# Re-ordering the step loops of four phases of a graph-network kernel: sort and filter, first edge layer, second propagation round, edge attention

## The chip, the cores and the metric

The kernel runs on one core of one Trainium2 chip. The metric is the device time of one execution in microseconds (us); lower is better. Five engines work side by side: TensorE (PE in the profile, its weight loads PEld), VectorE (DVE), ScalarE (ACT), GpSimd (POOL) and SyncE (SP). Each works through its own list of instructions in order, and they meet at semaphores: an instruction that waits holds back all that stands behind it on its engine.

## The reference, cut to what matters

A graph of 50000 nodes with 256 features and 25000 edges, sorted by destination, goes through four layers, each followed by `x = layernorm(x + layer(x))`:

```python
# layer 0: filter network on the edges, product with the source's features, sum per destination
W = (ssp(e_ji_basis @ fw1.T + fb1) @ fw2.T + fb2) * C[:, None]
agg = segment_sum((x @ w1.T)[src] * W, dst)
out = ssp(agg @ w2.T + b2) @ w3.T + b3
# layer 1: three rounds of propagation, each normalised
for _ in range(3):
    h = l2_normalize(segment_sum(vals[:, None] * h[col], row)); acc = acc + h
# layer 2: attention with 4 heads and a loop of each node to itself
alpha = exp(e - segment_max(e, dst)[dst]) / denom[dst]
out = relu(segment_sum(h[src] * alpha, dst) + bias)
# layer 3: attention with 8 heads, without the loop
```

## The kernel before, in words

The edges are padded to 25600 = 200 tiles of 128, worked on in `GROUPS` = 50 groups of four tiles (`K4`). The nodes are 98 groups (`NG`) of 512 rows. The kernel is a row of phases with a barrier between them: setup; `sort_and_filter`; index and boundary tables; `message_layer` (first edge layer); `propagation_round` 1, 2 and 3; `node_pass_two`; `attention_two`; `attention_three`.

Inside a phase every engine runs its own loop, written with the helper `weave`. An entry of it is `(lag, count, every, base, function)`: in iteration b the engine does the function for group b - lag, and the entries of one iteration are done in the order in which the list names them. So the order of an engine's list, and the lags, are set by hand. What keeps the engines together are the semaphore waits in each function (`wait_ge(s("name"), n)`), and the number of buffers behind `t.slot(n)`.

`sort_and_filter` sorts the edges by destination and by source, in two passes each (`d0`, `s0`, `s1`, `d1`; eight bits a pass). In each step VectorE marks the digits (`mark`) and reads the places out of the ranks (`positions`), TensorE ranks (`rank_step`), and GpSimd sends four tiles of rows with indirect DMAs (`send`, L788). Beside it run two streams: `EdgeFilter` (`ef`, in passes s0 and s1), the filter network on the edges: `turn`, `copy`, `hidden`, `softplus_act`, `softplus_dve`, `filters`, `add_bias`, `store`; and `NodeStart` (`n1`, in d0, s1 and d1), the first layernorm of all nodes: `load` (SP, L901), `statistics` (L913 and after), `scale`, `shift_rows`, `apply`, `store`. The node stream has four buffers; its load waits for the apply of four groups back.

`message_layer`: GpSimd gathers the source's and the destination's rows (eight indirect DMAs a step, L1130) and scatters the results seven steps later (four, L1139). TensorE turns the rows (`turn`, L1171), multiplies (`features`, L1179), sums runs of one destination (`runs`, L1210), and does the two output products (`first_out`, L1188, `second_out`, L1198). `runs` and `second_out` write the same PSUM tile `ps_a`: `second_out` of group t waits for the running update `carry_on` (VectorE, L1279) of group t+1, and `runs` of group t+2 for VectorE's `finish` (L1315) of group t. ScalarE does `softplus` in four instructions (L1245 to L1252) and writes the gather's indices (`places`, L1225).

`propagation_round` 2 finds, beside its sum, where each source's row lies: TensorE `rows` (L1439), ScalarE `finder.copy` (L1448), VectorE `mark` (L1456), TensorE `look` (L1466, 16 products), VectorE `pick` (L1474 to L1481), ScalarE `places` (L1632), then GpSimd gathers (four, L1526). The sum is VectorE `masks` (L1681), TensorE `inside` (L1601), ScalarE `totals` (L1647), VectorE `squares` (L1689), ScalarE `scale` (L1652 to L1659).

`attention_two` has twelve indirect DMAs a step (L1989, L1998). VectorE does `edge_scores`, `scans` (maximum of each run, L2145 and L2148), `subtract_max`, `messages` (L2181), `masks`, `own_loop`, `finish`, `shift`, `carry_in`. TensorE turns the scores for the scans (`scores_across`, L2020, into the PSUM tile `ps_max`), turns the maxima back (`maxima_back`), and sums (`inside`, `across`). ScalarE does `exp_fall` (L2078), which waits for `scans`, and `exp_prob` (L2082), for which `messages` waits.

## Time and profile before

| what | value |
|---|---|
| median of 3 runs | 7026.24 us (6998.19 to 7033.41) |
| the profiled execution's own time | 7007.67 us |
| its span, first to last instruction | 7005.9 us |
| granted TensorE clock, mean of the span | 0.73 of full speed |
| busy: PE, DVE, ACT, POOL | 63%, 67%, 42%, 60% |
| bytes moved by DMA | 999.08 MB, mean 143 GB/s |

The shares of busy time are averages over phases with different limits, so they say little by themselves. The kernel is read phase by phase: how long one step of a loop takes, how much of it each engine needs for its own instructions, and what ended each engine's idle time. A wait is written `A <- B`: A stood idle until B. "issue" is time in which an engine waited for nothing that the profile shows. The tool's figures of busy time leave out the issuing of DMAs by SP, but an indirect DMA that GpSimd issues counts as busy time of GpSimd.

### The profile page before, as it was taken

To read this page: it belongs to the slowest core of one execution; us is meant where nothing else is said; L and a number is where in the kernel's file an instruction comes from. 1 tells how busy PE (TensorE), PEld (TensorE's weight loads), DVE (VectorE), ACT (ScalarE), POOL (GpSimd) and SP (SyncE) were. 2 spreads that over 40 slices of the span, in tenths; PEclk is the share of its full clock that TensorE was granted. 3 is DMA by queue.
4 is the path that set the end of the run, shared out by engine and by line. 5 is a ranking of instruction groups with operands and counts; after the bars stand their busy time and mean duration, and the time that the engine had idled before them with its cause. 6 is when DMAs were issued, how large, how long until landed. Compare 5 with 4: busy or idle time off the path is not lost. (4 is left out here: it accounts for less than half of the span.)

```text
span 7005.9 us, 85506 instructions
## 1 busy us (share of the span) xinstructions
PE 4428.5 (63%) x17854; PEld 2899.6 (41%) x17854; DVE 4670.3 (67%) x15966; ACT 2953.6 (42%) x7609; POOL 4226.9 (60%) x3928
## 2 busy tenths in 40 slices
PE   5469674326888866566422238777756666568886
PEld 3347452115666644444211124444434333334443
DVE  7768775655666657555433338888868888857776
ACT  1236363322333326333322237777734444534443
POOL 3667364546777757543488854544466666577775
PEclk7779897557888878766655557887765555588886
DMA  2442347774333327433466647666654444233332
GB/s 72 128 73 67 75 126 181 255 215 125 122 118 119 123 68 244 134 101 98 128 143 143 144 121 264 261 257 260 260 204 121 125 124 124 83 103 109 108 108 70
DMA packets 762312, 999.08 MB, mean 143 GB/s; under 512 B 353702, under 2 KB 561776, under 8 KB 749437
## 3 DMA queue, kind: packets, MB, share of 16 engines
q1 hardware_dynamic: 581916, 647.65, 29.4%
q0 software_dynamic: 180064, 348.06, 18.1%
q14 instruction: 252, 2.06, 0.1%
q8 instruction: 80, 1.31, 0.1%
...
## 5 line engine op out<-in xcount | busy, mean ns | idle before, releaser
L1601 PE MATMUL l_acc<-l_x,l_same 128*128 128x256 f32 x1200 | 487.4, 576 | 736.6 <-DMA l_x<-h_rows,l_at 480.3
L1601 PEld LDWEIGHTS l_acc<-l_x,l_same 128*128 128x128 f32 x1200 | 333.8, 292 | 855.7 <-issue 400.7
L1526 POOL DMA_INDIRECT l_x<-h_rows,l_at x400 | 436.3, 1091 | 345.1 <-ACT l_at L1632 231.1
L1935 PE MATMUL n_prod<-wg,n_xT 128*128 128x264 f32 x1568 | 619.8, 533 | 0.0
L1860 POOL TENSOR_SCALAR n_h<-n_rec 128x1024 f32<-128x1024 f32 x98 | 275.2, 2808 | 523.5 <-ACT n_rec L1884 427.3
L760 PE MATMUL so_rank<-so_hot,ltri 128*128 128x256 bf16 x800 | 272.3, 340 | 469.1 <-DVE so_hot L658 463.9
L552 DVE BATCH_NORM_STATS2 n_stats<-n_x 128x6 f32<-128x256 f32 x1176 | 412.7, 413 | 44.1 <-DMA n_x<-a_rows 36.5
L1198 PE MATMUL l_pa<-w3T,l_soft 128*128 128x256 f32 x800 | 299.1, 554 | 167.8 <-DVE l_soft L1266 167.8
L1935 PEld LDWEIGHTS n_prod<-wg,n_xT 128*128 128x128 f32 x1568 | 352.1, 248 | 114.7 <-issue 33.6
L1130 POOL DMA_INDIRECT l_xs<-x_in,l_at x200 | 274.6, 1373 | 141.4 <-ACT l_at L1225 83.8
L1536 POOL DMA_INDIRECT a_rows<-l_h,l_at_last x200 | 320.0, 1600 | 60.9 <-issue 60.6
L788 POOL DMA_INDIRECT d_sorted<-so_rows,so_at x200 | 217.9, 1089 | 221.2 <-DVE so_at L719 151.6
L1689 DVE SCALAR_TENSOR_TENSOR l_square<-l_total 128x256 f32<-128x256 f32 x600 | 218.9, 418 | 191.9 <-ACT l_total L1647 191.9
L1647 ACT ACTIVATE l_total<-l_acc 128x1024 f32<-128x1024 f32 x150 | 152.1, 1014 | 443.5 <-PE l_acc L1601 443.4
L788 POOL DMA_INDIRECT s_sorted<-so_rows,so_at x200 | 207.1, 1035 | 204.9 <-DVE so_at L719 136.5
L1989 POOL DMA_INDIRECT l_xs<-x_rows,l_at x200 | 211.4, 1057 | 194.5 <-issue 186.7
L1198 PEld LDWEIGHTS l_pa<-w3T,l_soft 128*128 128x128 f32 x800 | 228.3, 292 | 238.8 <-issue 118.5
L760 PEld LDWEIGHTS so_rank<-so_hot,ltri 128*128 128x128 bf16 x800 | 95.0, 119 | 535.1 <-DVE so_hot L658 480.2
L1659 ACT ACTIVATE l_h<-l_total,l_rn 128x256 f32<-128x256 f32 x600 | 255.6, 496 | 126.7 <-DMA a_rows<-l_h,l_at_last 123.3
L788 POOL DMA_INDIRECT d_half_sorted<-so_rows,so_at x200 | 204.4, 1022 | 171.6 <-DVE so_at L719 114.4
L618 ACT ACTIVATE n_y<-n_x,n_off,n_rs 128x256 f32<-128x256 f32 x392 | 203.1, 588 | 244.3 <-DVE n_off L610 244.3
L2020 PE MATMUL l_ps_max<-ident,l_esc 128*4 128x128 f32 x400 | 91.8, 408 | 319.2 <-DVE l_run_max L2145 275.3
...
## 6 DMA issues: line engine op xcount, KB each, us to landing
...
h_rows<-l_h SPq DMA_DIRECT2D x100, 512.0 KB, 3.4
l_old<-h_rows SPq DMA_DIRECT2D x100, 512.0 KB, 5.2
...
```

The lines of the kernel that those rows point to most:

```text
L552: last = dve.bn_stats(stats[:, k, :], x[:, k, :])
L760: pe.matmul(out, c.ltri[:, :], sh.hot2[:, t.slot(2) * K4 + k, :], start=True, stop=False)
L788: pool.indirect_dma_start(self.out_dram[:, :], bass.IndirectOffsetOnAxis(ap=self.shared.at[:, u, k:k + 1], axis=0), self.shared.rows[:, u, ...
L1130: pool.indirect_dma_start(to[:, k, :], None, a["x"][:, :], bass.IndirectOffsetOnAxis(ap=at[:, u, kind, k:k + 1], axis=0)).then_inc(got, 16)
L1198: last = pe.matmul(tiles_of(ps_a)[:, k, :], soft[:, o, k * P:(k + 1) * P], c.w3T[:, o, :], start=(o == 0), stop=(o == 1))
L1526: pool.indirect_dma_start(x[:, u, k, :], None, table[:, :], bass.IndirectOffsetOnAxis(ap=at[:, u, k:k + 1], axis=0), bounds_check=rows - 1 ...
L1536: pool.indirect_dma_start(c.a_dram[:, :], bass.IndirectOffsetOnAxis(ap=at_last[:, u, k:k + 1], axis=0), h[:, u, k, :], None, bounds_check= ...
L1601: last = pe.matmul(acc[:, t.slot(accs), k, :], same[:, t.slot(4), k, :], x[:, t.slot(4), k, :], start=True, stop=True)
L1659: last = act.activation(h[:, v, k, :], total[:, v, k, :], ACT.Copy, scale=rn[:, u, k:k + 1])
L1689: last = dve.scalar_tensor_tensor(out=square[:, k, :], in0=total[:, t.slot(4), k, :], scalar=1.0, in1=total[:, t.slot(4), k, :], op0=ALU.m ...
L1860: pool.tensor_scalar(h[:, u, :, :], rec[:, t.slot(6), :, HALF:HALF + D], 0.0, None, ALU.max).then_inc(s("relu"), 1)
L1935: last = pe.matmul(prod[:, k, 0:HALF], xT[:, u, f, k * P:(k + 1) * P], c.wg[:, f, :], start=False, stop=(f == 1))
```

## The change

Nothing that is computed changes. In four phases the lists of `weave` get another order or other lags; one buffer grows in the sort, and one PSUM tile in the attention.

Sort and filter: `ef.hidden` and `ef.softplus_act` go one step later (lag 1), `ef.filters` and `ef.softplus_dve` to lag 2, `ef.add_bias` to 3, `ef.store` to 4; `pre` and `log` get four buffers. `n1.statistics` and `n1.scale` go to lag 1, `n1.shift_rows`, `n1.apply` and `n1.store` to lag 2, while `n1.load` stays at 0.

```diff
-        self.pre, self.log, self.soft = (sb(m, [P, 2, 2, 256]) for m in ("pre", "log", "soft"))
+        self.pre, self.log, self.soft = (sb(m, [P, n, 2, 256]) for m, n in (("pre", 4), ("log", 4), ("soft", 2)))
...
-        if not t.early(2):
-            act.wait_ge(s("soft"), t.g - 1)
+        if not t.early(4):
+            act.wait_ge(s("soft"), t.g - 3)
...
-                      node(p, 1, lambda t: n1.store(sp, t)) + unit(p, 3, lambda t: ef.store(sp, t)))
+                      node(p, 2, lambda t: n1.store(sp, t)) + unit(p, 4, lambda t: ef.store(sp, t)))
...
-                      unit(p, 1, lambda t: ef.softplus_dve(dve, t)) + unit(p, 2, lambda t: ef.add_bias(dve, t)) +
-                      node(p, 1, lambda t: n1.shift_rows(dve, t)) + node(p, 0, lambda t: n1.statistics(dve, t)))
+                      unit(p, 2, lambda t: ef.softplus_dve(dve, t)) + unit(p, 3, lambda t: ef.add_bias(dve, t)) +
+                      node(p, 2, lambda t: n1.shift_rows(dve, t)) + node(p, 1, lambda t: n1.statistics(dve, t)))
...
-                      unit(p, 0, lambda t: ef.hidden(pe, t)) + unit(p, 1, lambda t: ef.filters(pe, t)))
+                      unit(p, 1, lambda t: ef.hidden(pe, t)) + unit(p, 2, lambda t: ef.filters(pe, t)))
...
-                    weave(act, unit(p, 0, lambda t: ef.copy(act, t)) + node(p, 1, lambda t: n1.apply(act, t)) +
-                          node(p, 0, lambda t: n1.scale(act, t)) + unit(p, 0, lambda t: ef.softplus_act(act, t)))
+                    weave(act, unit(p, 0, lambda t: ef.copy(act, t)) + node(p, 2, lambda t: n1.apply(act, t)) +
+                          node(p, 1, lambda t: n1.scale(act, t)) + unit(p, 1, lambda t: ef.softplus_act(act, t)))
```

First edge layer (TensorE, ScalarE, VectorE):

```diff
-            weave(pe, [(1, GROUPS, 1, 0, features), (3, GROUPS, 1, 0, second_out), (0, GROUPS, 1, 0, turn),
-                       (2, GROUPS, 1, 0, first_out), (1, GROUPS, 1, 0, runs)])
+            weave(pe, [(1, GROUPS, 1, 0, features), (2, GROUPS, 1, 0, first_out), (3, GROUPS, 1, 0, second_out),
+                       (0, GROUPS, 1, 0, turn), (1, GROUPS, 1, 0, runs)])
...
-            weave(act, [(0, GROUPS, 1, 0, places), (6, GROUPS, 1, 0, places_last),
-                        (2, GROUPS, 1, 0, copies), (5, GROUPS, 1, 0, scale), (4, GROUPS, 1, 0, softplus)])
+            weave(act, [(0, GROUPS, 1, 0, places), (4, GROUPS, 1, 0, softplus), (2, GROUPS, 1, 0, copies),
+                        (6, GROUPS, 1, 0, places_last), (5, GROUPS, 1, 0, scale)])
...
-            weave(dve, [(4, GROUPS, 1, 0, normalize), (1, GROUPS, 1, 0, messages), (3, GROUPS, 1, 0, softplus),
-                        (0, GROUPS, 1, 0, masks), (2, GROUPS, 1, 0, add_bias), (3, GROUPS, 1, 0, finish),
-                        (1, GROUPS, 1, 0, carry_on)])
+            weave(dve, [(2, GROUPS, 1, 0, carry_on), (3, GROUPS, 1, 0, softplus), (1, GROUPS, 1, 0, messages),
+                        (0, GROUPS, 1, 0, masks), (4, GROUPS, 1, 0, normalize), (3, GROUPS, 1, 0, finish),
+                        (2, GROUPS, 1, 0, add_bias)])
```

Second propagation round (TensorE, the lags of ScalarE, VectorE):

```diff
-                weave(pe, [(0, GROUPS, 1, 0, lambda t: finder.rows(pe, t)), (5, GROUPS, 1, 0, inside),
-                           (1, GROUPS, 1, 0, lambda t: finder.look(pe, t))], 4)
+                weave(pe, [(0, GROUPS, 1, 0, lambda t: finder.rows(pe, t)), (1, GROUPS, 1, 0, lambda t: finder.look(pe, t)),
+                           (5, GROUPS, 1, 0, inside)], 4)
...
-            lags = (2, 6, 7) if n == 2 else (0, 3, 4)
+            lags = (2, 6, 8) if n == 2 else (0, 3, 4)
...
-                weave(dve, [(0, GROUPS, 1, 0, lambda t: finder.mark(dve, t)), (1, GROUPS, 1, 0, lambda t: finder.pick(dve, t)),
-                            (4, GROUPS, 1, 0, masks), (7, GROUPS, 1, 0, squares)], 4)
+                weave(dve, [(4, GROUPS, 1, 0, masks), (0, GROUPS, 1, 0, lambda t: finder.mark(dve, t)), (7, GROUPS, 1, 0, squares),
+                            (1, GROUPS, 1, 0, lambda t: finder.pick(dve, t))], 4)
```

Edge attention (TensorE, ScalarE, VectorE; `ps_max` gets two buffers):

```diff
-        ps_max, ps_back, spare = (c.ps("l2_ps_" + n, [P, 512], ctx=ctx) for n in ("max", "back", "spare"))
+        ps_max = c.ps("l2_ps_max", [P, 2, 512], ctx=ctx)
+        ps_back, spare = (c.ps("l2_ps_" + n, [P, 512], ctx=ctx) for n in ("back", "spare"))
...
-                pe.wait_ge(s("run_max"), t.g)
+                if not t.early(2):
+                    pe.wait_ge(s("run_max"), t.g - 1)
...
-            weave(pe, [stage(3, inside), stage(3, across, 0), stage(0, scores_across), stage(3, across, 1), stage(1, maxima_back),
-                       stage(3, across, 2), stage(3, fill), stage(3, across, 3), stage(3, fill)])
+            weave(pe, [stage(3, inside), stage(3, across, 0), stage(3, fill), stage(3, across, 1), stage(0, scores_across),
+                       stage(3, across, 2), stage(3, fill), stage(3, across, 3), stage(1, maxima_back)])
...
-            weave(act, [stage(0, places), stage(5, totals, 0), stage(3, exp_fall), stage(5, totals, 1), stage(4, exp_prob),
-                        stage(5, totals, 2), stage(8, scale), stage(5, totals, 3), stage(7, norm), stage(9, apply),
-                        stage(9, places_last)])
+            weave(act, [stage(0, places), stage(5, totals, 0), stage(4, exp_prob), stage(5, totals, 1), stage(5, totals, 2), stage(3, exp_fall),
+                        stage(5, totals, 3), stage(7, norm), stage(9, apply), stage(9, places_last),
+                        stage(8, scale)])
...
-            weave(dve, [stage(3, carry_in), stage(0, edge_scores), stage(2, subtract_max), stage(6, finish), stage(1, scans),
-                        stage(2, messages), stage(1, masks), stage(4, own_loop), stage(7, shift)])
+            weave(dve, [stage(3, carry_in), stage(0, edge_scores), stage(2, subtract_max), stage(7, shift), stage(1, scans),
+                        stage(6, finish), stage(2, messages), stage(1, masks), stage(4, own_loop)])
```

How the instructions then stand, at three places. First VectorE in the first edge layer, one iteration before and one now (`l_agg` is the running update of `carry_on`, `l_y<-l_y` `normalize`, `l_soft` `softplus`, `l_same` and `l_cont` `masks`, `l_xd` `add_bias`, `l_y<-l_pa` and the two rows after it `finish`).

```order
L1279 SCALAR_TENSOR_TENSOR l_agg<-l_cont,l_agg,l_pa 128x128 x8
L603 TENSOR_SCALAR l_y<-l_y,l_mv,l_rs 128x256 x4
L1300 SCALAR_TENSOR_TENSOR l_msg<-l_filt,cutoff,l_ph 128x256 x4
L1266 SCALAR_TENSOR_TENSOR l_soft<-l_pre,l_log 128x1024
L1290 TENSOR_TENSOR l_same<-l_keys,d_key 128x512
L1292 TENSOR_TENSOR l_cont<-l_keys 128x512
L1307 TENSOR_TENSOR l_xd<-l_xd,b 128x1024
L1315 TENSOR_TENSOR l_y<-l_pa,l_xd 128x1024
L552 BN_STATS l_stats<-l_y 128x6 x4
L557 BN_AGGR l_mv<-l_stats 128x2 x4
```

And now:

```order
L1279 SCALAR_TENSOR_TENSOR l_agg<-l_cont,l_agg,l_pa 128x128 x8
L1266 SCALAR_TENSOR_TENSOR l_soft<-l_pre,l_log 128x1024
L1300 SCALAR_TENSOR_TENSOR l_msg<-l_filt,cutoff,l_ph 128x256 x4
L1290 TENSOR_TENSOR l_same<-l_keys,d_key 128x512
L1292 TENSOR_TENSOR l_cont<-l_keys 128x512
L603 TENSOR_SCALAR l_y<-l_y,l_mv,l_rs 128x256 x4
L1315 TENSOR_TENSOR l_y<-l_pa,l_xd 128x1024
L552 BN_STATS l_stats<-l_y 128x6 x4
L557 BN_AGGR l_mv<-l_stats 128x2 x4
L1307 TENSOR_TENSOR l_xd<-l_xd,b 128x1024
```

`l_soft`, for which `second_out` waits, comes right behind the running update; `normalize` moves from the second place to behind the masks, and `add_bias` behind the statistics.

Second, VectorE in the second propagation round (`pf_hot` is `mark`, `pf_junk`, `s_place` and `s_w` `pick`, `l_same` `masks`, `l_square` and `l_guarded` `squares`), before:

```order
L1456 TENSOR_SCALAR pf_hot<-pf_row,pf_numbers 128x512 x2
L1474 SCALAR_TENSOR_TENSOR pf_junk,pf_place<-digits,pf_lo,pf_ps_found 128x256 x4
L1479 CAST s_place<-pf_place 128x4
L1481 SCALAR_TENSOR_TENSOR s_w<-pf_place,s_w 128x4
L1681 TENSOR_SCALAR l_same<-l_keys,s_key,s_w 128x128 x4
L1689 SCALAR_TENSOR_TENSOR l_square,l_ss<-l_total 128x256 x4
L1696 TENSOR_SCALAR l_guarded<-l_ss 128x4
```

And now:

```order
L1681 TENSOR_SCALAR l_same<-l_keys,s_key,s_w 128x128 x4
L1456 TENSOR_SCALAR pf_hot<-pf_row,pf_numbers 128x512 x2
L1689 SCALAR_TENSOR_TENSOR l_square,l_ss<-l_total 128x256 x4
L1696 TENSOR_SCALAR l_guarded<-l_ss 128x4
L1474 SCALAR_TENSOR_TENSOR pf_junk,pf_place<-digits,pf_lo,pf_ps_found 128x256 x4
L1479 CAST s_place<-pf_place 128x4
L1481 SCALAR_TENSOR_TENSOR s_w<-pf_place,s_w 128x4
```

The four `pick` products, which wait for TensorE's `look`, now stand last in the iteration, behind masks, marks and squares.

Third, ScalarE in the edge attention (the four `l_total` rows are `totals` of the four tiles in turn, `l_fall` is `exp_fall`, `l_prob` `exp_prob`, `l_rs` `scale`, `l_r` the first of `norm`), before:

```order
L2089 ACTIVATE l_total<-l_ps_acc 128x260
L2078 ACTIVATE l_fall<-l_fall 4x1
L2089 ACTIVATE l_total<-l_ps_acc 128x260
L2082 ACTIVATE l_prob<-l_prob 128x32
L2089 ACTIVATE l_total<-l_ps_acc 128x260
L564 ACTIVATE l_rs<-l_mv,consts 128x4
```

And now (the lines lie two further down):

```order
L2091 ACTIVATE l_total<-l_ps_acc 128x260
L2084 ACTIVATE l_prob<-l_prob 128x32
L2091 ACTIVATE l_total<-l_ps_acc 128x260 x2
L2080 ACTIVATE l_fall<-l_fall 4x1
L2091 ACTIVATE l_total<-l_ps_acc 128x260
L2096 ACTIVATE l_r<-l_r 128x1024
```

`exp_prob` no longer stands behind `exp_fall`, and so no longer behind VectorE's scans.

## Rows read from the trace of the kernel before

**Rows 1.** The page's head: span.
```profile
span 7005.9 us, 85506 instructions
```
**Rows 2.** Groups by tile: duration ns min/median/max, first and last start us.
```profile
L788 POOL DMA_INDIRECT d_half_sorted<-so_rows,so_at x200: 962/967/1906, 96.6 to 410.9; - x100
...
L788 POOL DMA_INDIRECT s_sorted<-so_rows,so_at x200: 962/967/1765, 781.7 to 1114.3; - x100
...
L788 POOL DMA_INDIRECT d_sorted<-so_rows,so_at x200: 963/969/1968, 1149.7 to 1553.3; - x100
...
L1279 DVE SCALAR_TENSOR_TENSOR l_agg<-l_cont,l_agg,l_pa x400: 339/345/350, 1631.2 to 2547.3; 128x128 f32<-128x128 f32 x134
...
L1456 DVE TENSOR_SCALAR pf_hot<-pf_row,pf_numbers x100: 337/349/363, 2911.0 to 3372.6; 128x512 bf16<-128x512 bf16 x100
```
**Rows 3.** Windows: us, busy (instructions) PE PEld DVE ACT POOL, PEclk, DMA share, GB/s.
```profile
200.00:300.00 100.00, 43.63 (x243) 29.09 (x241) 71.33 (x336) 21.34 (x48) 64.51 (x63) 0.74 0.44 128
500.00:600.00 100.00, 96.53 (x572) 73.80 (x572) 86.88 (x372) 60.92 (x115) 73.98 (x76) 1.00 0.30 66
860.00:960.00 100.00, 76.11 (x378) 54.32 (x378) 74.13 (x294) 65.30 (x133) 59.44 (x58) 0.91 0.47 131
1250.00:1350.00 100.00, 32.22 (x144) 19.46 (x144) 64.54 (x277) 32.01 (x72) 53.86 (x50) 0.57 0.74 252
1900.00:2100.00 200.00, 166.02 (x696) 125.40 (x694) 125.69 (x313) 69.72 (x110) 140.94 (x128) 0.87 0.39 121
3120.00:3220.00 100.00, 65.66 (x267) 48.70 (x268) 52.13 (x248) 36.60 (x90) 38.41 (x39) 0.66 0.32 99
5500.00:5700.00 200.00, 126.85 (x446) 77.65 (x445) 164.06 (x437) 88.50 (x292) 132.97 (x131) 0.58 0.43 127
```
**Rows 4.** Waits in passes d0, s1 and d1: us in total, times, longest.
```profile
DVE n_x L913 <- DMA n_x<-x_in: 74.1, 23, 6.1
...
DVE ef_soft L875 <- ACT ef_log L868: 68.0, 48, 3.3
...
DVE n_x L913 <- DMA n_x<-x_in: 123.3, 44, 4.8
```
**Rows 5.** Timeline of pass d1: start us, us, instruction, idle before.
```profile
1300.47 0.35 SPq L901 DMA_DIRECT2D n_x<-x_in  x1
...
1306.89 1.23 DVE L913 TENSOR_TENSOR n_x<-n_x,c 128x1024 f32<-128x1024 f32 x1 [2.98 <-DMA n_x<-x_in]
...
1307.20 1.76 POOL L788 DMA_INDIRECT d_sorted<-so_rows,so_at  x1 [0.30 <-issue]
```
**Rows 6.** The page's slices: GB/s in 40 equal slices of the span.
```profile
GB/s 72 128 73 67 75 126 181 255 215 125 122 118 119 123 68 244 134 101 98 128 143 143 144 121 264 261 257 260 260 204 121 125 124 124 83 103 109 108 108 70
```
**Rows 7.** Timeline of the first edge layer, one step.
```profile
2006.19 0.99 POOL L1130 DMA_INDIRECT l_xs<-x_in,l_at  x1 [1.82 <-ACT l_at L1225]
...
2007.69 1.22 DVE L1266 SCALAR_TENSOR_TENSOR l_soft<-l_pre,l_log 128x1024 f32<-128x1024 f32 x1
2008.77 3.30 POOL L1130 DMA_INDIRECT l_xs<-x_in,l_at  x1 [0.30 <-issue]
...
2009.04 5.35 PE L1198 MATMUL l_pa<-w3T,l_soft 128*128 128x256 f32 x16 [3.24 <-DVE l_soft L1266]
...
2010.03 1.22 DVE L1307 TENSOR_TENSOR l_xd<-l_xd,b 128x1024 f32<-128x1024 f32 x1
```
**Rows 8.** Timeline of the second propagation round, one step.
```profile
3150.07 0.48 DVE L1474 SCALAR_TENSOR_TENSOR pf_junk<-digits,pf_lo,pf_ps_found 128x256 bf16<-128x256 bf16 x1 [1.86 <-PE pf_ps_found L1466]
...
3153.49 3.77 PE L1601 MATMUL l_acc<-l_x,l_same 128*128 128x256 f32 x8 [3.36 <-DVE l_same L1681]
...
3158.77 1.01 POOL L1526 DMA_INDIRECT l_x<-h_rows,l_at  x1 [5.24 <-ACT l_at L1632]
```
**Rows 9.** Waits in the edge attention, 5170 to 6110 us.
```profile
PE l_ps_max L2020 <- DVE l_run_max L2145: 275.3, 48, 9.5
...
DVE l_msg L2181 <- ACT l_prob L2082: 106.7, 49, 2.3
```

10 lines of the change are left out of this document (5 added, 5 removed).

## The prediction

> **What bounds the kernel now.** The profiled execution took 7007.67 us, 18.6 us under the median of the runs shown; its span is 7005.9 us [rows 1]. I make the sum against this execution and add the 18.6 at the end. The page's shares of busy time settle nothing, as no engine passes 67%. So I went loop by loop through the four phases that the change touches.
>
> First, how long is a step? The groups by tile give the first and last start of something that every loop does [rows 2]. A sort pass sends 200 tiles, four a step: pass d0 takes (410.9 - 96.6) x 4/199 = 6.32 us a step, s1 6.69, d1 8.11. The running update of the first edge layer runs from 1631.2 to 2547.3 in 49 steps: 18.70 each. The marks of the second round run from 2911.0 to 3372.6: 9.42.
>
> Second, how much of a step do the engines need for themselves? I took a window inside each loop [rows 3]. GpSimd's own time is its busy time plus 0.30 us for every issue, the gap that stands ahead of each one even when nothing is awaited [rows 5, 7]. Divided by the steps in the window (issues/4, or /12 where a step has twelve):
>
> - d0: 63 issues are 15.75 steps; own time (64.51 + 18.9)/15.75 = 5.30 us.
> - s0: 19 steps of 5.26 us, own time 5.09.
> - s1: 14.5 steps, own time 5.30; VectorE busy 5.1 a step, TensorE 5.25.
> - d1: 12.5 steps, own time 5.51.
> - First edge layer: 10.67 steps, own time 16.8; TensorE busy 15.6.
> - Second round: 9.75 steps, own time 5.14; VectorE busy 5.35, TensorE 6.73.
> - Edge attention: 10.92 steps of 18.3 us, own time 15.8; VectorE busy 15.0.
>
> The reader is to see that in every loop but s0 the step is 1 to 4 us longer than the longest of these. No engine is the bound: the steps are set by rings of waits. Third, which rings? In d0 and d1 VectorE waits for the node load, 74.1 and 123.3 us [rows 4]. In d1 the load issued at 1300.47 serves an addition at 1306.89 [rows 5]: the load waits in SP's list behind the store of the group two back, and that store for ScalarE's apply. In s1 VectorE waits 68.0 us for the softplus of the same step [rows 4]. In the first edge layer TensorE stands 3.24 us until `l_soft` is there [rows 7], since on VectorE `normalize` and `messages` come first; the product that follows takes 5.35 us, while TensorE had a mean granted clock of 0.87 in that window, between the level of 1.2 and that of 2.4 GHz. GpSimd waits there for its indices [rows 7], which ScalarE writes only after the same chain. In the second round three engines wait for each other in one ring: `inside` 3.36 us for the masks, `pick` 1.86 for `look`, GpSimd 5.24 for the places [rows 8]. In the attention VectorE waits 106.7 us in all for `l_prob` [rows 9].
>
> **The change part by part.** No arithmetic, no transfer and no byte is added; instructions move, and every DMA stays on its queue. What it costs is depth: more steps lie between a load and its use.
>
> *Pass d0.* The node load now runs one group, two steps, further ahead of its use, so the ring load, statistics, shift, apply, store, load closes over three groups rather than two. The wait for the load goes; next is GpSimd at 5.30. I take 5.45: (6.32 - 5.45) x 49 = 43 us. Bounds: nothing, and 50 for 5.30.
>
> *Pass s0.* 5.26 against 5.09: 3 us.
>
> *Pass s1.* `hidden` and the softplus go one step later, so VectorE reads a log made in the step before. GpSimd, VectorE and TensorE then all stand near 5.2; three full engines never mesh, so I take 5.8: 0.89 x 46 = 41 us. Bounds 0 and 64 (5.30).
>
> *Pass d1.* The node load's ring is stretched as in d0, once a step. GpSimd allows 5.51. But a step moves 252 GB/s x 8.0 us = 2.02 MB [rows 3], and the fastest slice of the whole span shows 264 GB/s [rows 6], at which it takes 7.6. No row shows whether 264 is a limit or only what was asked for. I take 7.1, between 5.51 and 8.11 and nearer the row that measures transfers: 1.0 x 48 = 48 us, bounds 0 and 125. The Trainium skill (DMA: Bandwidth & Descriptors, section Specifications) puts the HBM limit of a core at about 358 GB/s; as an estimate from that figure a step would need 5.6 us, and the term would be 120 us instead of 48. No run here shows such a rate.
>
> *First edge layer.* TensorE does `first_out` and `second_out` back to back; VectorE has the running update first, then the softplus that `second_out` needs, and `normalize` later. ScalarE takes the softplus ahead of the copies, while TensorE is in `second_out` and `turn`. The wait of 3.24 us goes. GpSimd is next with 16.8 us. I add 0.5 for its start at each step: 17.3, and 1.4 x 46 = 64 us. Bounds: nothing, and 100, where GpSimd loses its delays too. For part of the 16.8 is one delay: an issue that takes 0.99 us took 3.30 [rows 7], beginning at 2008.77 and ending 0.82 us after `add_bias` (L1307) ended at 2011.25; the run of VectorE operations with two inputs in SBUF began with L1266 at 2007.69, 3.56 us in one piece. Now the same work stands at three places, softplus, masks and `add_bias`, each about as long as one issue with its gap (1.26 us), so each can catch one issue, for half its length on the mean: 1.8 us a step against the 2.3 of the row. I leave the 16.8 as it is. The Trainium skill (SBUF — State Buffer, section Who interferes with whom) holds that such a VectorE instruction contends with a GpSimd instruction that reads SBUF, and that the one that comes second is fully blocked until the first has ended. The row agrees with that; if each of the three places blocked for its full length, the delay would be up to 3.6 us and this term nearly nothing.
>
> *Second round.* With `look` ahead of `inside` on TensorE and `pick` last on VectorE, the masks use places found three steps earlier, and `inside` masks made a whole iteration before. The ring of [rows 8] opens. What is left is TensorE, 6.73 busy a step at a mean clock of 0.66, and VectorE's 5.35; I take 7.1 for small gaps: 2.3 x 47 = 108 us. Bounds: nothing, and 5.5 a step, 184 us, if TensorE's clock rises. ScalarE's `scale` a step later delays the store of rows and, behind it on SP, the next key load; that load still has a full step to land.
>
> *Edge attention.* `exp_prob` leaves the place behind `exp_fall`, which waits for the scans; and `messages` comes after `finish`, 4 us later. The 106.7 us vanish; VectorE's own 15.0 with its short semaphore gaps, some 16, and GpSimd's 15.8 are next, and gathers wait for `messages`. I count nine tenths: 96 us. Bounds 0 and 107. The second buffer of `ps_max` ends 275.3 us of waiting on TensorE [rows 9], which I cost at nothing: `inside` waits for `messages` anyway, and if that cover went, VectorE would still be the bound.
>
> *Depth.* Each loop drains longer. Two steps for each sort pass (26.4 us for the four), one in the second round, at most 62 us in all; while a pass drains, its last sends land and its table is reloaded anyway, so I take a fifth, 12, bounds 0 and 62.
>
> Sum: 43 + 3 + 41 + 48 + 64 + 108 + 96 - 12 = 391 us. 7007.7 - 391 = 6617; with the 18.6 us to the median, **6635 us**.
>
> **The rivals.**
>
> *The next bound comes sooner.* Every loop has a second engine close behind. Say d1 stops at 7.8 (transfers), d0 and s1 gain half, the first edge layer nothing since three delays replace one, the second round stops at 7.8 with TensorE at the low level, the attention gains 1.2 a step as GpSimd's twelve issues meet VectorE in new places: 21 + 20 + 15 + 0 + 76 + 54 - 12 = 174 us: about 6850. For it: own times within 10% of each other in s1 and the attention [rows 3]. The rule of the Trainium skill's page on SBUF, above, speaks for its part in the first edge layer. Against it: it needs all of them at once.
>
> *All waits go.* Each loop falls to its longest own time, TensorE's clock rises in the second round, and d1 runs at 6.0: 50 + 8 + 64 + 101 + 87 + 160 + 107 = 577 us: about 6450.
>
> *Only the depth stays: slower.* The place is the ends of the loops. If the next releaser of each ring comes as late as the one removed, steps keep their length, and the drains cost their full 62 us: about 7088. It decides where the mean gain of a step, over some 350 steps in these loops, is under 0.18 us. Against it: GpSimd's own time leaves 1 to 4 us open in six loops.
>
> *The change does nothing that can be measured*, gains and drains cancelling: about 7020. Half a percent, 35 us, is about the least that a measurement here can tell from no change.
>
> **How the numbers follow.** Forecast 0.57, next bound sooner 0.27, all waits go 0.09, only depth 0.04, nothing 0.03. Faster by over half a percent takes the first three: 0.93; same 0.03; slower 0.04. The range reaches from near the case in which all waits go, 6470, to just above the one in which the next bound comes sooner, 6880, and leaves out the last two cases and the far side of the third.
>
> **What would show it.** Right: d0 near 5.5 us a step, s1 5.8, d1 7.1, first edge layer 17.3 with GpSimd nearly without waits for `l_at`, second round 7.1, attention some 16 with the wait for `l_prob` gone, `DVE n_x <- DMA n_x` small in d0 and d1. Wrong: d1 still at 8 with more than 260 GB/s never seen (transfers are the limit); GpSimd issues of 2 to 3 us several times a step in the first edge layer (delays, not waits); the second round above 8 us with `inside` still waiting for masks; a wait of VectorE in the attention moved from `l_msg` to another line.

## The result and the profile after

The changed kernel takes 6435.28 us, median of 4 runs (6423.5 to 6445.83), beside 7012.22 for the kernel before on the same chip: a ratio of 0.9178, 95% interval 0.9138 to 0.9218. The forecast was 6635 with a range from 6470 to 6880. The direction was right, the gain was larger than forecast by 200 us, and the time lies 35 us below the range, close to the rival "All waits go" (6450). The profiled execution took 6445.83 us, its span is 6444.1 us, 561.8 less than before [rows 1]. The forecast was summed between two profiled executions, 391 us, so its terms miss by 171 us; the other 29 are the 18.6 us added for the median and the 10.6 by which the new profile lies above its own median.

The groups by tile, which answer to [rows 2], first the three sort passes, then the running update of the first edge layer and the marks of the second round:

```profile
L788 POOL DMA_INDIRECT d_half_sorted<-so_rows,so_at x200: 963/967/1857, 95.3 to 362.7; - x100
...
L788 POOL DMA_INDIRECT s_sorted<-so_rows,so_at x200: 962/967/1895, 724.1 to 1041.2; - x100
...
L788 POOL DMA_INDIRECT d_sorted<-so_rows,so_at x200: 963/969/2022, 1062.5 to 1403.7; - x100
...
L1279 DVE SCALAR_TENSOR_TENSOR l_agg<-l_cont,l_agg,l_pa x400: 339/343/349, 1480.4 to 2280.2; 128x128 f32<-128x128 f32 x134
...
L1456 DVE TENSOR_SCALAR pf_hot<-pf_row,pf_numbers x100: 333/349/471, 2642.2 to 2905.1; 128x512 bf16<-128x512 bf16 x100
```

From first to last start, before and after, each beside its term:

| part | us before | us after | us a step | gain | forecast |
|---|---|---|---|---|---|
| d0 | 314.3 | 267.4 | 5.37 | 46.9 | 43 |
| s0 | 286.4 | 274.8 | | 11.6 | 3 |
| s1 | 332.6 | 317.1 | 6.37 | 15.5 | 41 |
| d1 | 403.6 | 341.2 | 6.86 | 62.4 | 48 |
| first edge layer | 916.1 | 799.8 | 16.3 | 116.3 | 64 |
| second round | 461.6 | 262.9 | 5.37 | 198.7 | 108 |
| edge attention (`l_esc`) | 863.5 | 796.8 | 16.3 | 66.7 | 96 |
| `node_pass_two` (`n_h`), no line changed | 984.1 | 964.4 | | 19.7 | 0 |
| all that lies between | | | | 24.0 | -12 |

Of the last row 14 us lie in the gap between s1 and d1 (35.4 us before, 21.3 now); the rest is spread over phases in which no line changed.

The windows inside the seven loops (d0, s0, s1, d1, first edge layer, second round, attention), which answer to [rows 3]:

```profile
150.00:250.00 100.00, 54.94 (x296) 36.14 (x297) 86.39 (x415) 24.61 (x56) 77.44 (x75) 0.71 0.53 150
450.00:550.00 100.00, 96.28 (x574) 73.34 (x572) 86.66 (x367) 61.13 (x116) 76.09 (x77) 1.00 0.30 67
800.00:900.00 100.00, 78.79 (x399) 56.27 (x398) 78.58 (x302) 68.15 (x138) 65.22 (x63) 0.93 0.49 136
1150.00:1250.00 100.00, 39.62 (x187) 24.11 (x185) 81.08 (x347) 42.10 (x94) 64.81 (x62) 0.61 0.93 316
1700.00:1900.00 200.00, 171.92 (x764) 132.17 (x763) 139.20 (x346) 74.39 (x120) 156.42 (x144) 0.92 0.44 135
2750.00:2850.00 100.00, 72.59 (x495) 59.74 (x496) 91.73 (x442) 67.92 (x159) 77.59 (x74) 0.95 0.63 180
5000.00:5200.00 200.00, 151.38 (x496) 91.30 (x496) 174.80 (x474) 92.01 (x304) 156.85 (x142) 0.55 0.46 136
```

Read the fifth pair, GpSimd, with 0.30 us for each issue, as in the prediction. d0: 77.44 + 75 x 0.30 = 99.9 of 100 us. First edge layer: 156.42 + 43.2 = 199.6 of 200. Second round: 77.59 + 22.2 = 99.8 of 100. Attention: 156.85 + 42.6 = 199.5 of 200. GpSimd is full in these four, and in s0. Only s1 (84.1 of 100) and d1 (83.4) are still held by something else. In the second round TensorE's granted clock is 0.95, where it was 0.66; its busy time fell from 6.73 to 72.59/18.5 = 3.9 us a step.

The waits after, the first line in d0, the next three in s1, the last in d1, which answer to [rows 4]:

```profile
DVE n_x L913 <- DMA n_x<-x_in: 26.2, 12, 4.4
...
POOL s_sorted L788 <- DVE so_at L719: 126.3, 21, 78.4
...
DVE ef_soft L875 <- ACT ef_log L868: 60.4, 49, 3.5
...
PE ef_pst L826 <- DMA ef_ea<-d_half_sorted: 35.2, 24, 2.2
...
DVE n_x L913 <- DMA n_x<-x_in: 67.0, 27, 24.2
```

In s1 the wait for `ef_log` hardly fell (68.0 before). The page's slices, which answer to [rows 6]:

```profile
GB/s 74 146 82 68 73 134 178 317 228 154 134 134 136 123 140 245 132 179 153 144 143 139 108 255 264 273 265 267 254 146 133 140 132 133 71 113 108 108 106 66
```

The eighth slice, in d1, moves 317 GB/s: the 264 of the kernel before was what was asked for, not a limit. The Trainium skill (DMA: Bandwidth & Descriptors, section Specifications) has the limit at about 358 GB/s; the trace is under it, with the DMA engines busy 0.93 of the time in d1's window.

### The profile page after: what moved, and what is told of

Read it like the earlier page. It is cut to its first block and busy times, and to the rows that moved or that the text cites. A ratio compares the mean times of both kernels' runs of the same rounds, so it can differ in the third digit from the quotient of the medians.

```text
span 6444.1 us, 85587 instructions
## 1 busy us (share of the span) xinstructions
PE 4316.1 (67%) x17854; PEld 2819.5 (44%) x17854; DVE 4661.4 (72%) x15966; ACT 2955.8 (46%) x7609; POOL 4279.6 (66%) x3928
## 3 DMA queue, kind: packets, MB, share of 16 engines
q0 software_dynamic: 180064, 348.06, 19.7%
## 5 line engine op out<-in xcount | busy, mean ns | idle before, releaser
L1601 PE MATMUL l_acc<-l_x,l_same 128*128 128x256 f32 x1200 | 416.8, 508 | 579.8 <-DMA l_x<-h_rows,l_at 485.5
L1935 PE MATMUL n_prod<-wg,n_xT 128*128 128x264 f32 x1568 | 642.7, 549 | 0.0
L1601 PEld LDWEIGHTS l_acc<-l_x,l_same 128*128 128x128 f32 x1200 | 293.6, 257 | 677.9 <-DMA l_x<-h_rows,l_at 269.2
L709 DVE SCALAR_TENSOR_TENSOR so_junk<-so_hot,so_rank 128x256 bf16<-128x256 bf16 x800 | 287.6, 415 | 25.6 <-PE so_rank L762 25.6
L2646 POOL DMA_INDIRECT out<-l_y,l_at_last x200 | 229.2, 1146 | 96.4 <-issue 95.8
L1139 POOL DMA_INDIRECT a_rows<-l_y,l_at_last x200 | 241.4, 1207 | 77.9 <-issue 60.0
L1990 POOL DMA_INDIRECT l_own<-x_rows,l_at x200 | 248.0, 1240 | 61.0 <-issue 60.6
L1681 DVE TENSOR_SCALAR l_same<-l_keys,s_key,s_w 128x128 f32<-128x128 f32 x600 | 174.3, 376 | 141.3 <-DMA l_keys<-s_keys 121.3
L1999 POOL DMA_INDIRECT x_rows<-l_y,l_at_last x200 | 214.5, 1072 | 91.8 <-issue 57.3
```

What stands on the lines that cost most here:

```text
L709: last = dve.scalar_tensor_tensor(out=sh.junk[:, u * K4 + k, :], in0=sh.hot2[:, u * K4 + k, :], scalar=1.0, in1=sh.rank[:, u * K4 + k, :], ...
L1139: pool.indirect_dma_start(c.a_dram[:, :], bass.IndirectOffsetOnAxis(ap=at_last[:, v, k:k + 1], axis=0), y[:, v, k, :], None, bounds_check= ...
L1601: last = pe.matmul(acc[:, t.slot(accs), k, :], same[:, t.slot(4), k, :], x[:, t.slot(4), k, :], start=True, stop=True)
L1935: last = pe.matmul(prod[:, k, 0:HALF], xT[:, u, f, k * P:(k + 1) * P], c.wg[:, f, :], start=False, stop=(f == 1))
L1990: pool.indirect_dma_start(to[:, k, :], None, table[:, :], bass.IndirectOffsetOnAxis(ap=at[:, u, kind, k:k + 1], axis=0)).then_inc(got, 16)
```

## The experiments

**Each phase's edits alone.** The kernel before, with one of the four parts of the diff shown above: the second round's, the first edge layer's, that of sort and filter, that of the attention.

> The kernel before with the edits to the second propagation round alone. Theory A (each loop's gain is its own): the round falls from 9.42 to about 5.4 us a step, TensorE's granted clock in it from 0.66 to about 0.95, and the kernel gets shorter by what the traces show for this loop, 199 us, to about 6813 us. Theory B (TensorE's clock in this round was raised by the denser phases ahead of it): the waits go but the clock stays near 0.66, a step takes some 6.7 to 7.1 us, and the gain is the 108 to 130 us of the prediction, about 6900.

> The kernel before with the edits to the first edge layer alone. Theory A: 18.7 to 16.3 us a step, GpSimd without waits for its indices, 116 us less, about 6896 us. Theory B (part of the gain came with the other phases): a step near 17.3 us and 64 us less, about 6948.

> The kernel before with the edits to sort and filter alone. Theory A: the four passes and the gap ahead of d1 give 47 + 12 + 15 + 14 + 62 = 150 us, about 6862 us; s1 stays above 6.3 us a step. Theory B (the bytes of d1 are limited by what the memory gives, whatever the order): the same 150 here too, but later phases keep their times to 5 us. If the later untouched phases also get shorter by more than 10 us, something other than the lists moves them.

> The kernel before with the edits to the edge attention alone. Theory A: 17.6 to 16.3 us a step, 67 us less, about 6945 us, with GpSimd nearly without waits other than its 0.3 us gaps. Theory B (the loop was helped by the phases ahead): under 30 us.

Measured against 7023.13 us for the kernel before: second round 6822.05 (ratio 0.9713, 0.9678 to 0.9749), first edge layer 6869.41 (0.9772, 0.9739 to 0.9806), sort 6831.55 (0.9726, 0.9690 to 0.9762), attention 6953.79 (0.9900, 0.9867 to 0.9933). Phase by phase the four traces give the same times as the whole change: second round 265.1 us (262.9 in the whole change), first edge layer 799.8 (799.8), d1 341.3 (341.2), attention 800.8 (796.8). So each loop's gain is its own, theory A, and TensorE's clock in the second round needs nothing from other phases (0.93 in the run with these edits alone). But the edge layer's edits alone gave 154 us, not 116, and the sort's 192, not 150. The difference lies mostly where no line changed: `node_pass_two` took 954.6 and 962.8 us in these two, 988.3 and 984.4 in the other two, and in the sort's kernel the second round took 448.5 us, 13 less than before; for these 13 no cause is shown. In the edge layer and the attention three lists changed at once; which of them gives the gain was not parted. In the edge layer the two waits that the prediction named are gone in the changed kernel; before, from the first to the last running update, they were:

```profile
PE l_pa L1198 <- DVE l_soft L1266: 156.4, 48, 3.5
...
POOL l_xs L1130 <- ACT l_at L1225: 75.7, 33, 4.4
```

**Where VectorE's code lies.** In the kernel before, in `node_pass_two`, VectorE's waits and the instruction queue (packets, MB, share):

```profile
DVE n_work L575 <- issue: 69.2, 11, 7.0
DVE n_x L1801 <- POOL n_y L1849: 37.4, 33, 3.6
...
q14 instruction: 74, 0.61, 0.2%
```

VectorE stands 11 times for up to 7.0 us and waits for nothing that the profile shows, some 61 us apart, which is six groups of nodes and one round of its loop; and 74 packets of instructions are moved. The traces of the four kernels above part in the same way: 74 packets with the second round's or the attention's edits alone, 14 and 15 with the edge layer's or the sort's. So the next kernel only shifts VectorE's code, by four instructions:

```diff
             dve.memset(blocks[:, :, :], 0.0).then_inc(blocked, 1)
+            for i in range(4):
+                dve.memset(pad[:, i:i + 1], 0.0)
```

> The kernel before with four extra writes of zeros by VectorE into an unused tile of the setup phase, nothing else: all later VectorE code lies four instructions further on, where it lies in the kernel that has the edge-layer edits alone. Theory A (node_pass_two depends on where VectorE's code lies): first to last start of its n_h falls from 984 to 955 to 965 us, the instruction queue moves some 15 packets there in place of 74, VectorE's waits for nothing of 5 to 7 us are gone, and the kernel is 20 to 30 us shorter, near 6998. Theory B (something in the phases ahead changes node_pass_two): it stays at 984 to 988 us and the kernel within 8 us of before.

Measured: 6985.79 us, ratio 0.9943 (0.9921 to 0.9965); `node_pass_two` 948.9 us, 35 less than before. The same two views (its lines lie three further down):

```profile
DVE n_x L1804 <- POOL n_y L1852: 72.6, 80, 3.6
...
q14 instruction: 15, 0.12, 0.0%
```

The waits for nothing are gone, theory A; VectorE waits longer for GpSimd's `n_y` in their place, 72.6 us for 37.4. In the changed kernel this phase shows 16 packets. The Trainium skill (Runtime: NRT & Kernel Launch, section Instruction fetch mechanics) says that an engine holds two blocks of code, and that a taken branch to a place outside them fetches that block again; a loop that lies across one block more would then pay each time round. The packets and waits agree with that; the addresses of the blocks are not in the trace.

**Second round: order or clock?** First, the kernel before with filler products on TensorE:

```diff
-                weave(pe, [(0, GROUPS, 1, 0, lambda t: finder.rows(pe, t)), (5, GROUPS, 1, 0, inside),
+                weave(pe, [(0, GROUPS, 1, 0, lambda t: finder.rows(pe, t)),
+                           (0, GROUPS, 1, 0, lambda t: keep_warm(pe, c, ps_carry[:, 0, :], 16)), (5, GROUPS, 1, 0, inside),
```

> The kernel before with 16 filler products a step on TensorE in the second round, between the product that makes a row of digits and the sum, where TensorE waits anyway; the lists keep their old order. Theory A (the order is the cause; a higher clock only shortens the products that stand in the ring): TensorE's granted clock there rises from 0.66 to over 0.85, a step falls from 9.42 to 8 or 9 us at most, 20 to 70 us in all, and VectorE still waits for look. Theory B (the clock is the cause of most of the 199 us): a step of 5.4 to 6.5 us, 140 us or more.

Measured: 6961.73 us against 7024.61, ratio 0.9914 (0.9891 to 0.9937); the phase 394.1 us, 8.04 a step. Its window:

```profile
3100.00:3200.00 100.00, 73.47 (x522) 58.43 (x523) 61.22 (x294) 44.27 (x108) 48.61 (x47) 0.98 0.42 117
```

With the clock at 0.98 the products shrink (one of `inside` from 629 to 420 ns), which is worth 67 us of this phase, with 1.9 us a step of fillers on TensorE beside them; the other 131 need the edits. One point of the expectation fell: VectorE's wait for `look` went too, from 65.5 to 5.3 us inside the loop. What is left is the ring's: GpSimd's wait for the places, 223.7 us before from the first mark to the last, is still 152.6. Then one list at a time put back in the changed kernel:

```diff
-                weave(pe, [(0, GROUPS, 1, 0, lambda t: finder.rows(pe, t)), (1, GROUPS, 1, 0, lambda t: finder.look(pe, t)),
-                           (5, GROUPS, 1, 0, inside)], 4)
+                weave(pe, [(0, GROUPS, 1, 0, lambda t: finder.rows(pe, t)), (5, GROUPS, 1, 0, inside),
+                           (1, GROUPS, 1, 0, lambda t: finder.look(pe, t))], 4)
```

and, in the other kernel,

```diff
-                weave(dve, [(4, GROUPS, 1, 0, masks), (0, GROUPS, 1, 0, lambda t: finder.mark(dve, t)), (7, GROUPS, 1, 0, squares),
-                            (1, GROUPS, 1, 0, lambda t: finder.pick(dve, t))], 4)
+                weave(dve, [(0, GROUPS, 1, 0, lambda t: finder.mark(dve, t)), (1, GROUPS, 1, 0, lambda t: finder.pick(dve, t)),
+                            (4, GROUPS, 1, 0, masks), (7, GROUPS, 1, 0, squares)], 4)
```

> The changed kernel with TensorE's list of the second round put back (the sum ahead of look), VectorE's list and the lag of scale as changed. Theory A (either order alone opens the ring): a step of at most 5.8 us and the kernel within 25 us of the changed one. Theory B (both orders are needed): 7 to 8.5 us a step, 80 to 150 us more, and TensorE's granted clock back under 0.8.

> The changed kernel with VectorE's list of the second round put back (marks, pick, masks, squares), TensorE's list and the lag of scale as changed. Theory A (either order alone opens the ring): a step of at most 5.8 us, within 25 us of the changed kernel. Theory B (both are needed): 7 to 8.5 us a step, 80 to 150 us more.

Measured: 6437.45 and 6439.35 us; the phase 267.5 and 263.9 us, with clocks of 0.98 and 0.97. Theory A's times came in both, so neither order is needed beside the other edits. That one order alone opens the ring is not shown by this, as both kernels keep the third edit, ScalarE's `scale` one step later. That edit bears on a ring of its own, which shows in two waits of this phase in the kernel before:

```profile
ACT l_rn L1652 <- DVE l_guarded L1696: 266.1, 42, 8.3
...
DVE pf_hot L1456 <- ACT pf_row L1448: 118.2, 43, 2.9
```

The first is the longest of the phase: `scale` (L1652) stands last in ScalarE's list and waited for the `squares` (L1696) that stood last in VectorE's list of the same iteration. Behind it comes the next iteration's `finder.copy` (L1448), for which `mark`, then first in VectorE's list, waited. In the changed kernel the first wait is gone and the second is 4.3 us; with TensorE's list put back they are 0 and 1.8 us, with VectorE's 53.1 and 1.8, and with the fillers, where the lag is the old one, 201.6 and 123.6. So the lag of `scale` may be what opens the ring, with either list or alone; no run has the lists without it or it without the lists.

**First edge layer: GpSimd's issues.** The changed kernel with the second input of four instructions taken away (the second mask as the first):

```diff
-                dve.scalar_tensor_tensor(out=soft[:, :, :], in0=pre[:, :, :], scalar=0.0, in1=log[:, :, :],
-                                         op0=ALU.max, op1=ALU.add).then_inc(s("soft"), 1)
+                dve.tensor_scalar(soft[:, :, :], pre[:, :, :], 0.0, 1.0, ALU.max, ALU.mult).then_inc(s("soft"), 1)
...
-                dve.tensor_tensor(same[:, u, :, :], rows, along(side["key"][:, bass.ds(t.g * K4 + 1, K4)]), ALU.is_equal)
+                dve.tensor_scalar(same[:, u, :, :], rows, 1.0, 0.0, ALU.mult, ALU.is_equal)
...
-                dve.tensor_tensor(xd[:, v, :, :], xd[:, v, :, :], over_tiles(c.b3[:, :]), ALU.add).then_inc(s("xd"), 1)
+                dve.tensor_scalar(xd[:, v, :, :], xd[:, v, :, :], 1.0, 0.0, ALU.mult, ALU.add).then_inc(s("xd"), 1)
```

> The changed kernel, in which VectorE's four instructions of the first edge layer with two inputs from SBUF have one each: softplus leaves out the logarithm (it is a maximum with zero), the two masks compare with zero in place of the keys, and the bias is not added. The counts, sizes and waits stay. Theory A (what lengthens GpSimd's issues there are these instructions): nearly all issues last 0.95 us, the step falls from 16.3 to the 12 x 1.25 = 15.0 us of the issues alone or a few tenths more, 40 to 64 us less than the changed kernel. Theory B (the issues are long for another reason, such as the queue of descriptors): 16.3 us a step, within 15 us of the changed kernel.

And with these instructions in one piece:

```diff
-            weave(dve, [(2, GROUPS, 1, 0, carry_on), (3, GROUPS, 1, 0, softplus), (1, GROUPS, 1, 0, messages),
-                        (0, GROUPS, 1, 0, masks), (4, GROUPS, 1, 0, normalize), (3, GROUPS, 1, 0, finish),
-                        (2, GROUPS, 1, 0, add_bias)])
+            weave(dve, [(2, GROUPS, 1, 0, carry_on), (3, GROUPS, 1, 0, softplus), (0, GROUPS, 1, 0, masks),
+                        (2, GROUPS, 1, 0, add_bias), (1, GROUPS, 1, 0, messages), (4, GROUPS, 1, 0, normalize),
+                        (3, GROUPS, 1, 0, finish)])
```

> The changed kernel, in which VectorE of the first edge layer does softplus, masks and the bias in one piece behind the running update, and the messages after it. Theory A (the delay of GpSimd goes with the length of such a piece, as the row of 3.30 us before the change): some issues last over 3 us again, the step is 0.4 to 1 us longer than 16.3, 20 to 50 us more. Theory B (only the sum of these instructions matters, wherever they stand): within 10 us of the changed kernel.

Windows of the changed kernel, of the one with one input, and of the one in one piece:

```profile
1550.00:2250.00 700.00, 600.58 (x2705) 458.49 (x2704) 496.06 (x1230) 262.18 (x418) 547.95 (x500) 0.94 0.43 133
```

```profile
1550.00:2200.00 650.00, 575.72 (x2649) 447.83 (x2648) 430.71 (x1204) 257.57 (x412) 500.58 (x491) 0.96 0.47 141
```

```profile
1550.00:2250.00 700.00, 612.18 (x2769) 480.05 (x2768) 511.85 (x1255) 270.55 (x430) 544.87 (x510) 0.94 0.46 134
```

GpSimd is full in all three. What its issues last beyond 0.97 us each is, a step, (547.95 - 500 x 0.97)/41.7 = 1.51 us in the changed kernel, (500.58 - 476.3)/40.9 = 0.59 with one input, and (544.87 - 494.7)/42.5 = 1.18 in one piece. The first went as theory A says: 6397.57 us in all, the phase 757.4 us, 42 less. The second went against both theories: the phase is 20 us shorter, 779.8, where eleven profiles of kernels with the changed kernel's order in this layer lie between 793 and 800; the time in all, 6421.92 (0.9148, 0.9114 to 0.9182), does not part the two. Why one piece costs less is seen in a step of the changed kernel:

```profile
1729.54 1.22 DVE L1266 SCALAR_TENSOR_TENSOR l_soft<-l_pre,l_log 128x1024 f32<-128x1024 f32 x1
1729.57 2.08 POOL L1139 DMA_INDIRECT a_rows<-l_y,l_at_last  x1 [0.30 <-issue]
1730.67 1.65 DVE L1300 SCALAR_TENSOR_TENSOR l_msg<-l_filt,cutoff,l_ph 128x256 f32<-128x256 f32 x4
```

and in one of the kernel with one piece:

```profile
1733.72 1.22 DVE L1266 SCALAR_TENSOR_TENSOR l_soft<-l_pre,l_log 128x1024 f32<-128x1024 f32 x1
1734.05 1.79 POOL L1139 DMA_INDIRECT a_rows<-l_y,l_at_last  x1 [0.30 <-issue]
1734.86 0.69 DVE L1290 TENSOR_TENSOR l_same<-l_keys,d_key 128x512 f32<-128x512 f32 x1
1735.46 0.68 DVE L1292 TENSOR_TENSOR l_cont<-l_keys 128x512 f32<-128x512 f32 x1
1736.06 1.22 DVE L1307 TENSOR_TENSOR l_xd<-l_xd,b 128x1024 f32<-128x1024 f32 x1
1736.14 2.01 POOL L1139 DMA_INDIRECT a_rows<-l_y,l_at_last  x1 [0.30 <-issue]
```

An issue that begins during such an instruction ends about 0.85 us after it ended: 1730.76 + 0.89 in the first, 1734.94 + 0.90 and 1737.28 + 0.87 in the second. In the window of the changed kernel above, all 127 issues that begin in one of the four instructions end 0.82 to 0.94 us after it. `l_msg`, whose other input is in PSUM, delays nothing: the 46 issues that begin in it last 0.95 to 1.02 us. An issue loses what is left of the instruction that it falls into, so what counts is where the twelve issues of a step fall.

The kernel with one input shows the same delay behind the shorter instructions: 73 of the 75 issues that begin in one of the four end 0.82 to 0.90 us after it. The medians of these instructions are 0.42 to 0.69 us there, in place of 0.69 to 1.22. So what that run took away is length; that a second input is what holds an issue up, it does not show.

The 3.30 us of [rows 7], through three further instructions, did not come back. In the kernel before, 32 of the 43 issues that begin in `l_soft` between 1700 and 2500 us were held in this way and 11 got out behind `l_soft`; why the issue at 1734.05 got out, and most before the change did not, stays open.

**s1: what holds it?** The changed kernel with another order on ScalarE, with SP's stores later, and with both:

```diff
-                    weave(act, unit(p, 0, lambda t: ef.copy(act, t)) + node(p, 2, lambda t: n1.apply(act, t)) +
-                          node(p, 1, lambda t: n1.scale(act, t)) + unit(p, 1, lambda t: ef.softplus_act(act, t)))
+                    weave(act, unit(p, 0, lambda t: ef.copy(act, t)) + unit(p, 1, lambda t: ef.softplus_act(act, t)) +
+                          node(p, 2, lambda t: n1.apply(act, t)) + node(p, 1, lambda t: n1.scale(act, t)))
...
-                      node(p, 2, lambda t: n1.store(sp, t)) + unit(p, 4, lambda t: ef.store(sp, t)))
+                      node(p, 3 if p is s1 else 2, lambda t: n1.store(sp, t)) + unit(p, 5, lambda t: ef.store(sp, t)))
```

> The changed kernel, in which ScalarE of the sort passes does the softplus ahead of the node stream's apply and scale. Theory A (s1 gained little because ScalarE's scale waits for VectorE's statistics, last in VectorE's list, and the softplus stood behind it, so VectorE's next softplus waited as before): VectorE's wait for ef_log, 60.4 us in s1, falls under 20, and s1 from 6.37 to 5.5 to 5.9 us a step, 25 to 40 us. Theory B (the ring that sets s1 is another one, such as SP's load of the edge basis behind the two stores): s1 stays above 6.2 and the kernel within 10 us.

> The changed kernel, in which SP's stores of pass s1 and of the filter rows come one step later in its list (the node store one group, the filter store one step), so that the load of the edge basis stands behind stores that are ready. Theory A (the ring of s1 goes through SP: load of the edge basis, turn, hidden, softplus, apply, store, next load): TensorE's wait for the edge basis, 35.2 us, falls under 10, s1 from 6.37 to 5.5 to 5.9 us a step, 25 to 40 us. Theory B (VectorE's and ScalarE's order alone holds s1): above 6.2 us, the kernel within 10 us of the changed one.

> The changed kernel with both: SP's stores one step later, and ScalarE's softplus ahead of apply and scale, which alone made s1 121 us longer. Theory A (that loss was the ring through SP): the loss is gone, s1 at or under the time of the run with SP's stores alone, 5.4 to 5.9 us a step, and VectorE's wait for ef_log under 30 us. Theory B (the softplus ahead of apply delays s1 for another reason): over 7.5 us a step.

With ScalarE's edit alone the kernel took 6563.48 us, the pass 438.7 us in place of 317.1. Its waits in s1:

```profile
POOL s_sorted L788 <- DVE so_at L719: 252.3, 21, 79.4
DVE ef_soft L875 <- ACT ef_log L868: 178.3, 28, 8.5
...
PE ef_pst L826 <- DMA ef_ea<-d_half_sorted: 135.3, 23, 6.4
```

TensorE waits 135.3 us for the edge basis where it waited 35.2. The load of it stands in SP's list behind the store of the nodes, that store waits for ScalarE's `apply`, and `apply` now stands behind a softplus that waits for the product of that load. Neither theory expected the loss; the ring is the one that theory B names. With SP's stores a step later the pass takes 302.3 us, and 299.5 with both edits, 6.0 a step, at 6413.23 and 6409.53 us in all. So the loss of 122 us was this ring. The stores' place alone is worth 15 us of the changed kernel's pass, both edits 18 and 7 more in the gap ahead of d1; theory A had 25 to 40 for the stores. What holds s1 at 6.0, with VectorE waiting for `ef_log` 40.5 us still, stays open.

**d1: transfers?**

In the node load, `n1.short` being set for d1 alone:

```diff
-        sp.dma_start(self.x[:, t.slot(4), :, :], node_rows(self.a["x"], t.g)).then_inc(self.loaded[t.slot(4)], 16)
+        k = 1 if self.short else K4
+        sp.dma_start(self.x[:, t.slot(4), 0:k, :], node_rows(self.a["x"], t.g)[:, 0:k, :]).then_inc(self.loaded[t.slot(4)], 16)
```

> The changed kernel, in which the node loads of pass d1 bring one tile of four and leave the other three tiles with old data: 0.39 MB less of 2.04 MB a step; the order and all counts stay. Theory A (transfers set d1 now, at 316 GB/s): a step of 5.4 to 5.6 us, where GpSimd's own 5.4 is next, 40 to 50 us less, and the rate stays near 300 GB/s. Theory B (a ring of waits still sets it): 6.2 us or more and the rate falls to some 260 GB/s.

Measured: 6415.59 us, the pass 318.3 us in place of 341.2. Its window, beside the fourth of the changed kernel above:

```profile
1150.00:1250.00 100.00, 43.34 (x202) 26.78 (x203) 88.55 (x383) 43.30 (x99) 67.29 (x65) 0.57 0.83 281
```

It is 23 us less, half of what theory A expects. The step of 6.4 us is theory B's, and the rate, 281 GB/s after 316, lies between the two theories. So the bytes hold a part of d1; what holds the rest, with GpSimd at 86.8 of 100 us, was not parted further.

**Attention.** One buffer again, with its wait:

```diff
-        ps_max = c.ps("l2_ps_max", [P, 2, 512], ctx=ctx)
+        ps_max = c.ps("l2_ps_max", [P, 1, 512], ctx=ctx)
...
-                if not t.early(2):
-                    pe.wait_ge(s("run_max"), t.g - 1)
+                pe.wait_ge(s("run_max"), t.g)
```

> The changed kernel with one buffer of ps_max, as before the change. Theory A (the second buffer was worth nothing, GpSimd sets the step): within 10 us of the changed kernel. Theory B (TensorE's wait for the scans, 275 us before, comes back as time): 17 us a step or more, 35 to 70 us more.

And, with two buffers, one input for three instructions (the second mask as the first):

```diff
-                dve.tensor_tensor(same[:, v, :, :], rows, along(side["key"][:, bass.ds(t.g * K4 + 1, K4)]), ALU.is_equal)
+                dve.tensor_scalar(same[:, v, :, :], rows, 1.0, -1.0, ALU.mult, ALU.is_equal)
...
-                dve.tensor_tensor(split(msg[:, u, :, 0:D]), split(xs[:, v, :, 0:D]), spread(p), ALU.mult).then_inc(s("msg"), 1)
+                dve.tensor_scalar(msg[:, u, :, 0:D], xs[:, v, :, 0:D], 0.5, 0.0, ALU.mult, ALU.add).then_inc(s("msg"), 1)
```

> The changed kernel, in which three of VectorE's instructions of the edge attention that have two inputs from SBUF have one: the two masks compare with -1 (so no edge is ever summed), and the messages are half of the source's features in place of the product with the attention. Counts, sizes and waits stay. Theory A (GpSimd sets the step there, and its issues are lengthened by such instructions: 0.56 us a step in all before, 1.61 now): the excess falls under 1 us, a step from 16.3 to 15.5 us or less, 35 to 50 us off the phase. Theory B (another ring sets the attention, and GpSimd's longer issues only fill its waiting): within 12 us.

One buffer of `ps_max`: 6428.5 us, the phase 797.0: the second buffer is worth nothing, theory A. With one input: 6408.74 us, the phase 775.1, 22 us less, between the theories. Its window:

```profile
4990.00:5190.00 200.00, 153.61 (x502) 93.17 (x501) 166.68 (x477) 97.97 (x323) 156.42 (x144) 0.54 0.48 139
```

GpSimd is full (156.42 + 43.2 = 199.6 of 200), and what its issues last beyond 0.97 us fell only from 1.61 to 1.40 us a step: the issues met others of VectorE's instructions. So GpSimd is the full engine; that its delay goes with these three instructions alone has fallen.

**What the runs point to, together.** SP's stores later and ScalarE's softplus first in the sort, one piece in the edge layer, each with its diff above. Beside it the changed kernel itself ran again:

> The changed kernel with what the runs point to: SP's stores one step later and ScalarE's softplus first in s1 (27 us in two runs of the phase and the gap behind it), and in the first edge layer softplus, masks and bias in one piece (20 us in that phase). Theory A (they add up): 6435 - 47 = 6388 us, between 6375 and 6400. Theory B (later phases give it back): above 6410.

> The changed kernel itself, on the same chip as the two others, for the comparison: 6425 to 6445 us by its earlier runs, 0.915 to 0.918 of before.

Measured on the same chip: 6390.38 us (ratio to before 0.9086, 0.9065 to 0.9108), and the changed kernel 6435.36 (0.9147, 0.9122 to 0.9172). The difference of 45 us is near the 47 that theory A adds up. By the two traces 23 lie between the start of s1 and the start of d1 and 15 in the edge layer; the two profiled executions lie 52 us apart, and the other 13 fall where the two kernels do not differ. This version beats both kernels.

## Why the prediction was right and where it failed

**Right: what bounds the loops.** That rings of waits set the steps, and that GpSimd's own time is next, is what the windows after show in five of the seven loops, where GpSimd is full: d0 takes 5.37 us a step (5.45 forecast). s0, d0 and d1 came within 15 us of their terms, `ps_max` was worth nothing, and `l_prob`'s wait is gone. That the rival "All waits go" comes within 15 us is in good part luck: its terms for s1, d1 and the attention are 127 us too high, those for the edge layer and the second round 68 too low, and 44 came from parts that it doesn't have.

**Failed: "What is left is TensorE, 6.73 busy a step at a mean clock of 0.66 ... I take 7.1".** This is the largest miss, 91 us. The 6.73 was measured while TensorE stood idle for a third of the step, at a clock between the levels of 1.2 and 2.4 GHz. Once the ring was open its granted clock was 0.95 and its work took 3.9 us; GpSimd's 5.4 is the bound. Even the term's upper bound, 184, was too low: 5.5 a step over fewer than the 49 steps. The filler run shows what a higher clock does under the old lists, 67 of 199 us. The ring was also read without its longest wait, ScalarE's 266.1 us in `scale`; the prediction took the later `scale` for a cost alone.

**Failed: "I add 0.5 for its start at each step: 17.3, and 1.4 x 46", in the first edge layer.** 52 us. GpSimd starts each step without a gap: with 0.30 us for each issue the long window is full, 547.95 + 150 = 698 of 700 us. The 16.8 itself held, 700/41.7 in that window. Its delays, reckoned over a whole window, hardly changed: (140.94 - 128 x 0.97)/10.67 = 1.57 us a step before [rows 3], 1.51 after; the 2.3 against 1.8 of the text came from a single issue. So the 0.5 is 23 us of the miss. Most of the rest lies in the first steps, as the scatters begin only seven steps after the gathers: the first eight steps have 81 issues where eight later ones have 96, and took 113 us in place of 145, which is why a step is 16.8 us in the window and 16.3 over the phase. The rule of the Trainium skill (SBUF — State Buffer, section Who interferes with whom), that the instruction that comes second is blocked until the first has ended, agrees with the 127 issues above. The 3.6 us a step at which the term would have been nearly nothing were not reached.

**Failed: s1, "I take 5.8", 25 us too much.** The step left out SP: the load of the edge basis stands behind a store that waits for ScalarE, and VectorE's wait for the softplus hardly fell. With the stores later s1 is 15 us shorter; the other 10 stay open.

**Failed: attention, "I count nine tenths", 29 us too much.** GpSimd's 15.8 was taken as fixed. A mean issue went from 132.97/131 = 1.015 us [rows 3] to 156.85/142 = 1.105 us as VectorE filled up, 1.1 us a step: the mechanism that stood in the rival "The next bound comes sooner". The run with one input in three of VectorE's instructions took 22 us off; which instructions hold the rest up is not shown.

**d1, 14 us too little**: the 264 GB/s to which it leaned was no limit. **The drains**: forecast at 12 us lost; between the loops the kernel got shorter by 24 instead, 14 of them ahead of d1. **Not in the sum at all**: `node_pass_two`, 20 us.
